# A transformer pair of layers: the order of loads, setup products, batch 1's projections and batch 2's norm in the prologue

**Profiler page.** One profiled execution on the slowest core, in us unless ns is written; L12 is line 12 of the kernel. 1 busy time (PEld: TensorE's weight loads), 2 busy tenths in 40 slices (PEclk: granted clock), 3 DMA queues, 4 the chain that ended last, 5 costly groups with the idle time before them and its releaser, 6 DMA issues.

```text
span 435.2 us, 14077 instructions
## 1 busy us (share of the span) xinstructions
PE 382.3 (88%) x5404; PEld 289.4 (67%) x5404; DVE 300.2 (69%) x1031; ACT 198.6 (46%) x400; POOL 115.2 (26%) x185
## 2 busy tenths in 40 slices
PE   0967996999999899989999999999999998793587
PEld 0843775776877577757786677658766866593466
DVE  4852566878777877778776877787777777656451
ACT  4423411843574357443754356434843464353024
POOL 3522013321512250325022322323221402050205
PEclk9985899999999999999999999999999999896579
DMA  7434272051016100610043002410070000000000
GB/s 254 102 55 153 67 153 106 21 103 36 2 29 110 36 4 20 109 39 0 14 90 62 1 14 64 53 36 14 24 105 1 2 14 3 2 14 0 0 2 12
DMA packets 20526, 20.94 MB, mean 48 GB/s; under 512 B 3852, under 2 KB 18444, under 8 KB 19724
## 3 DMA queue, kind: packets, MB, share of 16 engines
q1 hardware_dynamic: 19820, 17.89, 18.6%
q10 hardware_dynamic: 672, 2.59, 2.0%
HBM read 16.09 MB, written 4.24 MB: 47 GB/s over the span
## 4 chain that ended last, share of the span: by engine, by line
PE 48%; issue 19%; DVE 17%; POOL 6%; ACT 4%; DMA 3%; DVEq 2%; SPq 1%; POOLq 0%; ACTq 0%
PE A L822 5%; PE A L819 4%; PE M L926 4%; PE O L841 4%; PE M L841 3%; PE F L1001 3%; PE F L917 2%; POOL l_rs_s L443 2%; DVE l_xn_s L1244 2%; PE M L969 2%; PE M L970 2%; DMA bo_s<-in_bo 2%; PE F L882 2%; DVE mx L1269 2%; POOL inter L472 2%
## 5 line engine op out<-in xcount | busy, mean ns | idle before, releaser
L472 POOL TENSOR_TENSOR inter<-inter,cbs 128x256 f32<-128x256 f32 x64 | 44.4, 725 | 86.6 <-ACT cbs L628 85.7
L440 POOL TENSOR_TENSOR l_ve_s<-l_mv_s,eps 128x2 f32<-128x2 f32 x32 | 6.3, 196 | 143.1 <-DVE l_mv_s L1239 143.1
L555 ACT ACTIVATE PT<-A 128x512 f32<-128x512 f32 x64 | 36.9, 593 | 15.7 <-PE A L822 15.3
L1001 PE MATMUL F<-md_s,inter 128*128 128x128 f32 x288 | 42.7, 283 | 0.5 <-POOL inter L472 0.5
L1269 DVE TENSOR_REDUCE mx<-A 128x4 f32<-128x384 f32 x64 | 35.3, 553 | 9.5 <-PE A L799 9.1
L1001 PEld LDWEIGHTS F<-md_s,inter 128*128 128x128 f32 x288 | 37.5, 191 | 4.9 <-POOL inter L472 2.9
L1244 DVE TENSOR_SCALAR l_xn_s<-x_s,l_mv_s,l_rs_s 128x128 f32<-128x128 f32 x64 | 25.4, 439 | 18.1 <-POOL l_rs_s L443 18.1
L621 ACT ACTIVATE ga<-M 128x256 f32<-128x256 f32 x48 | 18.4, 382 | 39.5 <-PE M L970 39.5
L926 PE MATMUL M<-PG,AT 128*128 128x128 f32 x256 | 36.3, 283 | 0.0
L917 PE MATMUL F<-BV,G 128*128 128x512 f32 x64 | 33.0, 597 | 0.0
L969 PE MATMUL M<-x4T,mg_s 128*128 128x256 f32 x96 | 32.6, 423 | 0.0
(11 more groups left out here) (244 smaller groups left out, 859.1 us busy)
## 6 DMA issues: line engine op xcount, KB each, us to landing
K<-kd SPq DMA_DIRECT2D x21, 160.0 KB, 4.2
Q<-qd SPq DMA_DIRECT2D x24, 128.0 KB, 5.0
qd<-parts_s SPq DMA_DIRECT2D x24, 64.0 KB, 1.5
kd<-parts_s SPq DMA_DIRECT2D x24, 64.0 KB, 1.6
x_s<-in_x SPq DMA_DIRECT2D x8, 128.0 KB, 2.1
ctxT_s<-in_ctxT SPq DMA_DIRECT2D x8, 128.0 KB, 2.1
ctxn<-in_ctx SPq DMA_DIRECT2D x8, 128.0 KB, 2.1
ctx_all<-in_ctxT SPq DMA_DIRECT2D x1, 1024.0 KB, 7.6
```

The source lines that it names most:

```text
L472: pool.tensor_tensor(inter[:, c, :], inter[:, c, :], cbs[:, c % 4, :], ALU.mult)\
L555: nc.scalar.activation(PT[:, n % 2, 8 * (k % 2):8 * (k % 2) + 8, :].rearrange("p h q -> p (h q)"), A[k % 2][:, :], ACT.Exp).then_inc(sem[" ...
L1001: last = pe.matmul(Y[:, P * t:P * t + P], inter[:, c, P * t:P * t + P], md[:, c, :], start=(c == 0 and t == 0), stop=(c == MC - 1), skip_g ...
```

**Timings so far.**

| | before |
|---|---|
| median of 3 runs (lowest to highest) | 439.54 us (436.98 to 441.72) |
| the profiled execution, its time and span | 437.01 us, 435.2 us |
| busy share of the span: TensorE, VectorE, ScalarE, GpSimd | 88%, 69%, 46%, 26% |
| mean granted TensorE clock | 0.949 of full speed |

**Reference program.**

```python
x = x + L0_xattn(layernorm(x), ctx)   # 16 heads of 8, sliding window: softmax over a band of 64 + 1 keys; wq, wk, wv, wo
x = x + L0_ffn(layernorm(x))          # quantized linear 128 -> 512, depthwise conv of 3, silu, quantized linear back
x = x + L1_xattn(layernorm(x), ctx)   # 16 heads of 64, no softmax: ((x Wq + bq) (ctx Wk + bk)^T * s) (ctx Wv + bv) Wo + bo
x = x + L1_ffn(layernorm(x))          # 16 experts of 64, top 4 of 2 of 4 groups by a sigmoid gate, plus a shared expert
```

**Change tried.** It reorders the prologue; nothing is computed otherwise. ScalarE issues the loads of Wv and Wo only after the first loads (w0, columns, bo) have landed. SyncE issues the last spread of batch 0's keys in ScalarE's place, loads batch 1's x behind the spreads, and issues the loads of the feed-forward weights, bo1 and the context sums ahead of the spread of batch 0's maxima. TensorE runs the product of Wk and Wq in two halves, the first once the low parts are kept, the second behind batch 0's row maxima; it does batch 1's transposes and projections between row units 3 and 4. GpSimd makes `pick` after batch 1's split and the rows `bown` ahead of batch 0's second norm; only the sums' part (`own_sums`) stays where it was. VectorE fills `pick` after batch 0's maxima, and does batch 2's norm statistics after row unit 3 of batch 1 and its application after unit 5, instead of behind the eighth unit and at the head of iteration 1.

```diff
             load_ctxT(1)
             keep(0, 1)
-            load_x(1)
             keep(0, 2)
             have(sp, "qk_kept", 0)
             spread_queries(sp, 0, 0)
             have(sp, "low_kept", 0)
+            sp.wait_ge(s_pad, 16)
+            sp.wait_ge(s_ones, 1)
             spread_queries(sp, 0, 1)
+            spread_keys(sp, 0, 1)
+            load_x(1)
             have(sp, "qk_rows", 0)
             load_ctx(0)
-            spread_max(0)
             load(sp, "ffn", FFN_LOADS)
             sp.dma_start(bo1[:, :], a["bo1"].partition_broadcast(P)).then_inc(loaded["sums"], 16)
             sp.dma_start(ctx_all[:, :, :], a["ctxT"].rearrange("b p s -> p b s")).then_inc(loaded["sums"], 16)
+            spread_max(0)
             spread_parts(1)
             load_x(2)
...
                     norm("l1", t + 2)
-            def own_rows():
+            def own_biases():
+
+                pool.wait_ge(s_fix, 3)
+                pool.wait_ge(s_setv, SV_DIAG)
+                pool.tensor_tensor(bown[:, :, :], brow[:, None, :].broadcast_to([P, B, P]),
+                                   own[:, :, None].broadcast_to([P, B, P]), ALU.mult).then_inc(s_fixr, 1)
+
+            def own_sums():
                 pool.wait_ge(s_fix, 5)
                 pool.tensor_tensor(psum_b[:, :], psum[:, :], brow_n[:, :], ALU.add).then_inc(s_fixr, 1)
-                pool.wait_ge(s_setv, SV_DIAG)
+                pool.wait_ge(s_fixr, 2)
                 which = own[:, :, None].broadcast_to([P, B, P])
-                pool.tensor_tensor(bown[:, :, :], brow[:, None, :].broadcast_to([P, B, P]), which, ALU.mult).then_inc(s_fixr, 1)
-                pool.wait_ge(s_fixr, 1)
                 pool.tensor_tensor(pown[:, :, :], psum_b[:, None, :].broadcast_to([P, B, P]), which, ALU.mult)\
                     .then_inc(s_fixr, 1)
...
             make_key_masks()
             norm("l1", 1)
-            make_pick()
             split_rem(1)
             split_low(1)
+            make_pick()
+            own_biases()
             norm("l2", 0)
             residual(1)
             norm("l1", 2)
-            own_rows()
+            own_sums()
             pool.wait_ge(loaded["sums"], N_SUMS)
             iteration(1)
...
             load(act, "queries", [(Wq, "Wq")])
             load(act, "keys", [(Wk, "Wk")])
-            load(act, "l1", L1_LOADS)
             wait_made(act, s_fill, FILLS, "pad")
...
                 .then_inc(s_ones, 1)
             act.wait_ge(loaded["l0"], N_L0)
+            load(act, "l1", L1_LOADS)
             nc.scalar.activation(bqs[:, :], bq, ACT.Copy, scale=SCALE0).then_inc(s_seta, 1)
             act.wait_ge(s_seta, 1)
...
             split_mid(0)
             setup(2, 4)
+            bias_row(0)
             act.wait_ge(s_pad, 16)
             act.wait_ge(s_ones, 1)
             have(act, "qk_kept", 0)
             spread_keys(act, 0, 0)
-            have(act, "low_kept", 0)
-            spread_keys(act, 0, 1)
-            setup(0, 2)
-            bias_row(0)
+            setup(0, 1)
             bias_row(1)
             front(1)
             proj(1)
+            setup(1, 2)
             split_mid(1)
             exps(0, 0, 4)
...
             def setup_products(first, last):
-                if first == 0:
+                if first < 2:
                     pe.wait_ge(loaded["keys"], 16)
                     pe.wait_ge(s_setv, SV_WQ)
...
             values_proj(0)
             setup_products(2, 4)
-            setup_products(0, 2)
             setup_bias_row(0)
+
+            have(pe, "low_kept", 0)
+            setup_products(0, 1)
             pe.wait_ge(s_fix, 1)
             setup_bias_row(1)
             wait_made(pe, s_const, CONSTS, "mask_t")
-            row_scores(0, 0, 8)
-            max_rows(0)
+            row_scores(0, 0, 4)
             pe.wait_ge(s_fix, 3)
             front(1)
             qk_proj(1)
+            row_scores(0, 4, 8)
+            max_rows(0)
+            setup_products(1, 2)
             first_iteration()
             iteration(1)
...
             def iteration(t, stage1=True, stage2=True, nxt=True, nxt2=True, second=False):
-                if nxt:
+                if nxt and not second:
                     front_apply(t + 1)
                 if stage2:
...
                 ffn_max(0)
                 ffn_quant(0)
-                for k in range(8):
+                for k in range(4):
+                    row_max(1, k)
+                front(2)
+                for k in range(4, 6):
+                    row_max(1, k)
+                front_apply(2)
+                for k in range(6, 8):
                     row_max(1, k)
                 max_parts(1)
-                front(2)
             fill_first()
...
             setup_value_bias()
             front(1)
-            fill_rest()
             front_apply(1)
             for k in range(8):
                 row_max(0, k)
             max_parts(0)
+            fill_rest()
             setup_magnitudes()
             setup_sums()
```

**Estimate beforehand.** TensorE, 88% busy, was taken to bound the kernel's body, the change winning only a constant in the first 80 us. Net gains of 2.3 us and 2.0 us, summed as 4.3 to 4.5 us, gave 435.1 us, range 431.8 to 438.8.

**Outcome.** The kernel now needs 0.51% more time.

The changed kernel took 440.74 us (median; 438.45 to 442.84), the kernel before 438.06 us beside it (435.42 to 441.90). The medians lie 2.68 us apart; the ratio, estimated over all executions, is 1.0051, 95% interval 1.0030 to 1.0072. The change made the kernel slower by half a per cent, about 2.2 us. The profiled execution of the changed kernel is the quickest of its executions (438.45 us, span 436.6), 1.44 us above that of the kernel before, so its rows show less than the whole loss.

What follows compares the result with a forecast made beforehand.

Steps and rivals of the forecast that it cites:

- Wv and Wo behind the first loads: Prologue, first projection: its wait for small loads ends near 8.5 us instead of 10.66; 1.5 us for batch 0's parts.
- The 0.9 us that was set aside for ScalarE's issuing of the two loads: Prologue, after the first projection's wait ends near 8.5 us: ScalarE spends some 0.9 us issuing Wv and Wo.
- The first row maximum 1.5 us earlier: Batch 0's row scores: setup copies no longer held back by ScalarE; first maximum about 1.5 us earlier, not more.
- The projection ahead of the last units: Batch 1's projection before batch 0's last four row units: third key scores at about 39 us, not 41.21; net gain 2.3 us.
- What it said of ScalarE: Moving batch 1's projection takes ScalarE's copies and split out of the way of the first exponentials, which hold third key scores.
- 2.1 us "at this clock": Length put on batch 1's projection ahead of the last four row units; gives back most of the 1.5 us.
- Batch 2's norm among the row maxima: Start of iteration 1: TensorE's 2.57 us wait at 75.59 us disappears, also the second application's stretching beside bown; net 2.0 us.
- delays the last two maxima by about 0.6 us: Cost put on batch 2's norm among the row maxima: about 0.6 us for the last two maxima; net 2.0 us.
- The other side: Prologue: x lands after spreads; low-clock projection delays key scores 4 us: 442 us. Slower by over 1% got 0.05.

**Why the prediction was wrong.**

The prediction was 435.1 us and faster, with 438.8 us as its upper end; the kernel took 440.74 us and was slower, 1.0051 times the kernel before. The main cause is the order around batch 0's row units in the prologue (the eight pieces of work from which VectorE takes the row maxima): batch 1's x is loaded behind the spreads (the six DMAs that read batch 0's queries and keys back), and batch 1's projection is done ahead of the last four units. Together they make the row maxima late. With these two put back, and nothing else, the ratio to the kernel before fell from 1.0051 (1.0030 to 1.0072) to 0.9941 (0.9904 to 0.9978). A second cause, apart from it, is that batch 2's norm was moved beside a long GpSimd product; moving it by one row unit, and nothing else, brought the ratio to 0.9972 (0.9942 to 1.0001).

The forecast was reckoned from 439.54 us, a median of three executions; beside the changed kernel the kernel before took 438.06 us. What missed is the difference: a gain of 4.4 us was forecast, and about 2.2 us were lost.

- **Wv and Wo behind the first loads: 1.5 us forecast.** Right, and under-sized. The first projection started at 8.36 us and not 10.66, and ScalarE's first copy of the parts at 10.42 us and not 12.77: 2.35 us. The 0.9 us that was set aside for ScalarE's issuing of the two loads cost nothing here: ScalarE was done with them at 8.45 us, before TensorE had anything for it to copy. But the lead did not reach the row units. The six spreads of queries and keys, 864 KB, ended near 26.1 us against 27.1 us before, and TensorE waited 5.79 us for them.
- **The first row maximum 1.5 us earlier.** This is the first step that failed: it came 1.06 us later (28.91, 27.85 us before). The prediction saw that x now queues behind the spreads and that its norm stands ahead of the maximum on VectorE, and put no size on it. x took 8.2 us to land (2.1 us in its old place), VectorE waited 9.06 us for it, and statistics, GpSimd's root and application took another 2.6 us (26.34 to 28.91 us). With the load of x put back alone, the first maximum came at 27.16 us.
- **The projection ahead of the last units: a net gain of 2.3 us by the third block of key scores, near 39 us.** This step failed too: that block came at 43.01 us, against 41.21 before. What it said of ScalarE did come: with x put back alone, at the same low clock as before, the block started 4.74 us after the maxima were sent (37.98 to 42.72 us) and not 6.42 (34.79 to 41.21). But in the changed kernel the maxima were sent 4.23 us later, at 39.02 us, and two things were missed. First, in its old place the projection cost little: the kernel before did it from 33.93 to 37.1 us, while the maxima travelled from 34.79 to about 37.3 us to be read back as rows of Q. Between the units it stands ahead of the maxima (31.27 to 34.5 us), and its old place is then left with half the products of Wk and Wq and 2.13 us of waiting. Second, 2.1 us "at this clock" was held for the projection only; the wait of 5.79 us brought the granted clock from 1.00 to 0.50 before the first unit, so that the mask product of a unit took 0.50 us and not 0.34. Keeping TensorE busy with unused products through that wait, along with x in its old place and the norm moved by one unit, kept the clock at 1.00 until about 35 us, and the third key scores came at 38.97 us with the projection still between the units; the ratio was 0.9893 (0.9845 to 0.9940), 4.7 us below the kernel before and close to the gain that was forecast.
- **How the two parts share the loss.** By the times they add up within the intervals. The ratio was 1.0009 (0.9974 to 1.0045) with the load of x put back alone, 0.9975 (0.9935 to 1.0015) with the projection put back alone, and 0.9941 with both: 0.42%, 0.76% and 1.10% below that of the change, the first not clear of noise. In the profiled executions batch 1's first row unit started 1.02, 0.38 and 4.50 us earlier than the 63.37 us of the changed kernel. 1.67 us of the last are at the third block of key scores. The rest goes with the clock behind it: with both put back it was at 1.00 from 41 us on, in the changed kernel it was low from 43.2 to 50.0 us.
- **Batch 2's norm among the row maxima: 2.0 us forecast.** The step that failed is that it "delays the last two maxima by about 0.6 us". The first application began at 71.18 us, just after GpSimd had begun the 1.90 us product pown, and took 1.93 us, the second 0.33. The 2.57 us wait for the norm was replaced by one of 2.42 us for the maxima, and the clock fell to 0.50 in it. The prediction looked at bown, the product that the change moved away, and not at pown, its neighbour that stays. One row unit earlier both applications took 0.60 us, and the stretch from batch 1's first row unit to the key scores of iteration 1 took 12.83 us, against 15.27 before the change: 2.44 us, so the forecast of 2.0 us was about right for a place ahead of pown. The Trainium skill, page "SBUF — State Buffer", section "Who interferes with whom", says that VectorE and GpSimd share a port pair, that `tensor_scalar` can take it, that "whoever issues first gets the shared pair for the whole instruction", and that `tensor_reduce` never contends on trn2. This trace agrees: 1.93 us for the application beside pown and 0.33 for the one behind it, and 0.56 us as ever for the reductions beside pown.
- **The other side.** The rival named in the prediction, x landing only after the spreads and the projection at the low clock, is in the main what happened: the first maximum came 1.06 us later than before, and the third block of key scores 4.0 us later than forecast. Its 442 us was a loss of 2.5 us on the time that it was reckoned from, and 2.2 us were lost. That the sizes meet is in part luck, since the loss of the norm beside pown, which it does not name, is in the measured time.

On the clock, the Trainium skill's page "TensorE: Matmul & The Clock Gate", section "What's actually happening", says that it is set by how busy the array has been. The rows agree: it fell at 22.7 us, in the 5.79 us wait, and stayed at 1.00 until about 35 us when that wait was filled.

What stays open: how much of the loss is clock and how much is order, as separate sums. The rows are of single executions, and when the clock rises differs between executions of the same work: in the kernel that only moves batch 2's norm, whose program is the same up to batch 1's row units, it stayed low from 25.0 to 48.9 us, where the changed kernel had it up from 36.3 to 43.2 us, and the third block of key scores came at 44.00 and not 43.01 us. The fall at 73.9 us, too, is there in the changed kernel and with the projection put back alone, but not with x put back, alone or with the projection, though the wait for the maxima was 2.4 us in all of them. No edit took the clock apart from the order over enough executions to price it.

**What to carry to other kernels.**

Before work is moved forward, ask what its old place cost: work that fills a wait which stays is free there, but moved into a chain on which others wait it is paid in full. A load moved behind a burst of transfers delays everything that stands behind its consumer in an in-order stream, so follow the consumer's engine and not only the load. When VectorE work is moved, look at what GpSimd does in the new place, and when TensorE waits for microseconds, as the 5.79 us here, price the work behind the wait at the lower clock as well. Compare rows of single executions only where the difference is larger than that between two executions of the same work.

**What the runs showed of the hardware that was not expected.**

The spreads of batch 0 ended at 25.8 to 26.2 us in the changed kernel and in all six experiments, although their first issue lay between 15.99 and 16.78 us, and although the last was issued at 17.5 to 18.5 us, some 4 us before the last one of the kernel before (22.2 us, ended at 27.1 us). At 864 KB in about 10 us (16.07 to 26.1 us) this is some 88 GB/s, where the loads that followed moved at over 300 GB/s (28.4 to 29.6 us). The DMA engines were not idle meanwhile: in the changed kernel their busy share was 1.03, 1.01, 0.79 and 0.62 in the four stretches of 2 us from 18 to 26 us. Each of these transfers writes 16 rows. The Trainium skill, page "SBUF — State Buffer", section "Door 1: The DMA port swizzle (why `[64,N]` ≈ `[32,N]`)", gives 104 GB/s, measured with 1 MiB, for a transfer to partitions 0 to 15; no run here changes the number of rows, so that this is the cause was not shown.
